# A mixture-of-experts layer: the output ring is credited ahead of the row scatters, and the last return plane is summed by PE

**Profile.** The page is one execution under the profiler, slowest core; times in us unless marked ns, Lnnn a source line. Parts: engine busy times, 40 slices in busy tenths (PEclk is TensorE's granted clock), DMA queues, the critical chain, the costliest instruction groups (busy, mean ns, idle before and its releaser), DMA issues.

```text
span 397.4 us, 8503 instructions
## 1 busy us (share of the span) xinstructions
PE 273.3 (69%) x1485; PEld 217.9 (55%) x1486; DVE 269.2 (68%) x732; ACT 170.4 (43%) x409; POOL 170.2 (43%) x194
## 2 busy tenths in 40 slices
PE   0003299778761000099999999997899999997791
PEld 0002174435660000088888888886678888886640
DVE  3899879946520000278888888886678888887676
ACT  1152344210231000056766676665566766675400
POOL 7034402267677777534443333343234333343200
PEclk9999999989967555589999999999999999999996
DMA  7992000025984333237456676777877485779955
GB/s 227 422 426 117 1 1 2 0 92 182 324 269 172 145 138 135 109 100 217 130 180 203 191 218 211 232 233 235 245 227 241 137 280 166 223 223 391 396 179 174
DMA packets 38412, 77.43 MB, mean 195 GB/s; under 512 B 6318, under 2 KB 23450, under 8 KB 36605
## 3 DMA queue, kind: packets, MB, share of 16 engines
q1 hardware_dynamic: 17308, 41.11, 31.0%
q10 hardware_dynamic: 12960, 16.23, 14.9%
q0 software_dynamic: 8128, 19.94, 13.4%
HBM read 47.71 MB, written 32.16 MB: 201 GB/s over the span
## 4 chain that ended last, share of the span: by engine, by line
PE 38%; issue 14%; DVE 11%; DMA 11%; POOL 9%; SPq 3%; DVEq 1%; ACT 1%; POOLq 0%; ACTq 0%
PE bank L1215 15%; PE bank L1254 14%; POOL xs L543 9%; PE bank L1240 4%; PE bank L1209 3%; DMA d_ring<-w_down 3%; DMA rows<-xs 3%; DMA xs<-xw,sidx 2%; DMA s_int<-ret 1%; DVE x L1033 1%; DVE gtop L846 1%; DVE x L1024 1%; SPq L400 1%; DMA early_c<-w_gu 1%; DVE gu_lo L348 1%
## 5 line engine op out<-in xcount | busy, mean ns | idle before, releaser
L553 POOL DMA_INDIRECT ret<-early,idx x84 | 81.5, 971 | 132.3 <-DVE early L1014 126.9
L1254 PE MATMUL bank<-d_ring,early_c 88*128 x336 | 89.6, 389 | 1.1 <-issue 0.7
L348 DVE TENSOR_TENSOR gu_lo<-early_c,gu_hi 128x704 fp32r<-128x704 f32 x87 | 76.8, 883 | 0.8 <-ACT gu_hi L344 0.6
L543 POOL DMA_INDIRECT xs<-xw,sidx x64 | 63.1, 985 | 27.4 <-issue 26.0
L1240 PE MATMUL bank<-ident,early_t 128*88 128x128 f32 x168 | 33.5, 281 | 53.8 <-DVE early_t L361 53.5
L344 ACT ACTIVATE gu_hi<-early_c 128x704 fp32r x87 | 68.0, 782 | 5.6 <-SPq L407 5.6
L670 ACT ACTIVATE early_c<-bank 88x256 f32<-88x256 f32 x84 | 32.1, 382 | 86.6 <-PE bank L1240 86.6
L1254 PEld LDWEIGHTS bank<-d_ring,early_c 88*128 88x128 f32 x336 | 58.5, 192 | 11.3 <-issue 5.0
L1215 PE MATMUL bank<-gu_hi,r_hi 128*128 128x352 f32 x170 | 62.5, 368 | 2.0 <-DVE r_lo L354 2.0
L1011 DVE SCALAR_TENSOR_TENSOR idx<-beyond,rows 128x1 int32 x84 | 13.2, 157 | 62.5 <-POOLq L557 49.9
L1215 PE MATMUL bank<-gu_hi,r_lo 128*128 128x352 f32 x170 | 55.5, 327 | 0.0
(11 more groups left out here) (231 smaller groups left out, 301.7 us busy)
## 6 DMA issues: line engine op xcount, KB each, us to landing
rows<-xs ACTq DMA_DIRECT2D x90, 176.0 KB
early_c<-w_gu SPq DMA_DIRECT2D x37, 352.0 KB
ret<-late SPq DMA_DIRECT2D x8, 1024.0 KB, 15.0
d_ring<-w_down SPq DMA_DIRECT2D x36, 176.0 KB
xc<-ret SPq DMA_DIRECT2D x2, 1024.0 KB, 7.2
s_int<-ret SPq DMA_DIRECT2D x2, 1024.0 KB, 9.4
ret<-early,idx POOLq DMA_INDIRECT x84
xc<-x SPq DMA_DIRECT2D x2, 512.0 KB, 4.2
```

The source lines that it names most:

```text
L348: v.tensor_tensor(gu_lo[:, b:b + 1, :], gu_ring[:, bass.ds(nth % R, 1), :], gu_hi[:, b:b + 1, :].bitcast(fp32), ALU.subtract).then_inc(glo ...
L543: pool.indirect_dma_start(out=xs, out_offset=bass.IndirectOffsetOnAxis(ap=sidx[:, c, at:at + 1], axis=0), in_=xw[:, c, :], in_offset=None, ...
L553: pool.indirect_dma_start(out=ret, out_offset=bass.IndirectOffsetOnAxis(ap=idx[:, place:place + 1], axis=0), in_=y[:, place, :], in_offset ...
L1254: ins = pe.matmul(OB[b][:, 0:H], iT[:, b, s, :], d_ring[:, place, s, :], start=(s == 0), stop=(s == 1))
```

**Timings so far.**

| | us |
|---|---|
| median of 3 runs (lowest, highest) | 399.45 (398.95, 399.61) |
| the profiled execution: its own time | 399.22 |
| its span, first to last instruction | 397.4 |
| PE busy in the span | 273.3 (69%) |
| DVE busy | 269.2 (68%) |
| ACT busy, POOL busy | 170.4, 170.2 (43% each) |
| the 64 scatters on POOL (L543), busy | 63.1 |
| the 84 sends on POOL (L553), busy | 81.5 |
| mean granted TensorE clock, as a share of full speed | 0.919 |

**Computes.**

```python
x = x + xattn(layernorm(x), ctx_2048)          # fp8 quantise-dequantise, then einsum
h = layernorm(x)
scores = sigmoid(h @ gate_w.T)                 # 64 experts in 8 groups
choice = scores + e_bias                       # top 4 groups, then top 8 experts
cw[t, e] = 2.5 * scores / sum(chosen scores)   # 0 where not chosen
for e in experts:                              # I = 176
    y += (silu(h @ Wg[e].T) * (h @ Wu[e].T)) @ Wd[e].T * cw[:, e:e+1]
out = x + y + (silu(h @ sg.T) * (h @ su.T)) @ sd.T
```

**Change tried.** The 24 opening credits of the output ring are given before POOL's waits for the scatters' inputs, so ahead of all 64 scatters. The buffers of the planes change order: plane 3, and so plane 6, goes to `xf`, plane 4, and so plane 7, to `s_int`. PE adds planes 0 to 2 into the four banks without closing the sums, and then, quarter by quarter as plane 7 arrives, adds that quarter to its bank with one more matmul. DVE adds planes 3 to 6 as before and then each bank once; the four additions of plane 7's quarters by DVE are gone, and SP stores a quarter after its bank's addition.

```diff
-        homes = [(xc, 2), (late, 1), (s_int_f, 1)]
+        homes = [(xc, 2), (late, 1)]
-        planes = [... for home, count in homes for n in range(count)] + [xf]
-        planes.append(early_b[:, :].rearrange("p (c h) -> p c h", c=C))
+        planes = [... for home, count in homes for n in range(count)]
+        planes += [xf] + [home[:, 0:PLANE].rearrange("p (c h) -> p c h", c=C) for home in (s_int_f, early_b)]
         back = planes + planes[PE_RANKS:PE_RANKS + TOPK - len(planes)]
...
+            pool.sem_inc(y_home, YRING)
             pool.wait_ge(xf_ok, C)
             pool.wait_ge(cw_ok, 1)
             pool.wait_ge(dest_ok, 1)
...
-            pool.sem_inc(y_home, YRING)
             pool.wait_ge(filled, TOPK * 16)
...
             for q in range(LAST):
-                v.wait_ge(low_ranks_ps, q + 1)
-                step(add_quarter(q, turned(q)))
-            for q in range(LAST):
-                v.wait_ge(final_in[q], 16)
-                if q == 0:
-                    settle()
-                add_quarter(q, back[TOPK - 1][:, q * CL:(q + 1) * CL, :]).then_inc(y_sum, 1)
+                v.wait_ge(bank_ranks_ps, q + 1)
+                add_quarter(q, turned(q)).then_inc(y_sum, 1)
...
             for q in range(LAST):
                 for k in range(PE_RANKS):
-                    ins = pe.matmul(bank[q][:, :], ident[:, :], back[k][...], start=(k == 0), stop=(k == PE_RANKS - 1))
-                ins.then_inc(low_ranks_ps, 1)
+                    pe.matmul(bank[q][:, :], ident[:, :], back[k][...], start=(k == 0), stop=False)
+            for q in range(LAST):
+                pe.wait_ge(final_in[q], 16)
+                pe.matmul(bank[q][:, :], ident[:, :], back[TOPK - 1][...], start=False, stop=True).then_inc(bank_ranks_ps, 1)
```

More of the change, by code:

```diff
@@ L216, in xattn_moe_kernel @@
         late = sb("late", [P, PLANE])
-        homes = [(xc, 2), (late, 1), (s_int_f, 1)]
-        planes = [home[:, n * PLANE:(n + 1) * PLANE].rearrange("p (c h) -> p c h", c=C) for home, count in homes for n in range(count)] + [xf]
-        planes.append(early_b[:, :].rearrange("p (c h) -> p c h", c=C))
+        homes = [(xc, 2), (late, 1)]
+        planes = [home[:, n * PLANE:(n + 1) * PLANE].rearrange("p (c h) -> p c h", c=C) for home, count in homes for n in range(count)]
+        planes += [xf] + [home[:, 0:PLANE].rearrange("p (c h) -> p c h", c=C) for home in (s_int_f, early_b)]
         back = planes + planes[PE_RANKS:PE_RANKS + TOPK - len(planes)]
@@ L262, in xattn_moe_kernel @@
         top_ok, top_ps, max_ok, max_ps, ranks_ok = (sem(n) for n in ("top_ok", "top_ps", "max_ok", "max_ps", "ranks_ok"))
-        low_ranks_ps, plane_sum = sem("low_ranks_ps"), sem("plane_sum")
+        bank_ranks_ps, plane_sum = sem("bank_ranks_ps"), sem("plane_sum")
         y_sum, done = sem("y_sum"), sem("done")
@@ L1264, in _ @@
                 for k in range(PE_RANKS):
-                    ins = pe.matmul(bank[q][:, :], ident[:, :], back[k][:, q * CL:(q + 1) * CL, :].rearrange("p c h -> p (c h)"),
-                                    start=(k == 0), stop=(k == PE_RANKS - 1))
-                ins.then_inc(low_ranks_ps, 1)
+                    pe.matmul(bank[q][:, :], ident[:, :], back[k][:, q * CL:(q + 1) * CL, :].rearrange("p c h -> p (c h)"),
+                              start=(k == 0), stop=False)
+            for q in range(LAST):
+                pe.wait_ge(final_in[q], 16)
+                pe.matmul(bank[q][:, :], ident[:, :], back[TOPK - 1][:, q * CL:(q + 1) * CL, :].rearrange("p c h -> p (c h)"),
+                          start=False, stop=True).then_inc(bank_ranks_ps, 1)
 def kernel(x, ctx_2048, L0_ffn_gate_w, L0_ffn_e_bias, L0_ffn_gate_proj, L0_ffn_up_proj, L0_ffn_down_proj,
```

**Outcome.** Run time went down by 11.4%.

The changed kernel takes 353.88 us (median of four executions, 351.95 to 355.39), against 399.2 us (four, 398.88 to 399.61): a ratio of 0.886 with a 95% interval of 0.881 to 0.891. The prediction was 356.0 us. The profiled execution has a span of 351.4 us against 397.4 us, so 46.0 us went.

A forecast was written before the change was run, and what follows sets the result against it. The credit's position in POOL's queue was taken to hold the expert loop. 397.4 - 43.8 (credit) + 1.3 (clock) + 0.8 (contention) - 1.5 (tail) = 354.2 us of span, plus 1.8 us: 356.0 us, range 352 to 362 us.

The forecast's parts named there:

- What bounds the kernel: Middle of the kernel: DVE waits 49.9 us at the loop's first result because POOL gives the ring's credits after 64 scatters.
- The gate: Early loop: ACT's request for tile 8's rows needs the fourth rank; tile 3 at about 129.4 us, gain 43.8 us.
- The clock: Tile 3, after PE stands some 5 us: lower clock adds 1.3 us, or none if 5 us are too short.
- Contention: Between 129 and 167 us, tiles share DMA engines with scatters: 0.8 us added, bounds 0 and 3 us.
- Scatters beside DVE: During the scatters, POOL writes descriptors beside DVE's subtraction L348: no slowdown, priced at nothing.
- rival (2): During the scatters: L348 holds every scatter 0.88 us, they end at 187 us, 10 us stall, 366 us; chance 0.04.
- The ring: Loop during the scatters: 24 places suffice; credit 25 at 172 to 174 us, tile 24 wants it at 184 us.
- A wait of DVE on L565: Loop after the opening credits: DVE waiting for POOL's returned credits would show the forecast wrong; no size given.
- Rival (1): Sends after the scatters cannot keep up: 384 us at 9.2 us landings, 419 us at 11 us; chance 0.06.
- The tail: From DVE's first plane to the end: PE takes over DVE's four quarter additions, -1.5 us, bounds -2.5 and +1.5 us.
- rival (3): Early loop: tile 8 needs only three ranks, ACT never stands, tile 3 at some 123 us, 348.5 us; chance 0.04.
- (4): Loop stays held until the scatters end by rows needing all ranks: 392 us; chance 0.04.

The follow-up runs named there:

- Experiment 1: The kernel before with only the early credit, without the tail's change: 355.79 us, ratio 0.8915.
- Experiment 8: The changed kernel with every request for rows from tile 6 on waiting for one rank more, at most eight: 362.28 us, ratio 0.9105.
- experiment 9: The changed kernel with the planes' buffers in the order s_int, early_b, xf: 355.76 us, ratio 0.888.
- experiment 4: The changed kernel run again, nothing altered: 353.11 to 357.24 us, ratio 0.890.
- experiment 5: The changed kernel with rows asked for five tiles ahead instead of six: 355.91 us, ratio 0.8948.
- experiment 6: The changed kernel with rows asked for four tiles ahead instead of six: 395.56 us, ratio 0.984.
- experiment 7: The changed kernel with DVE's two-input subtraction L348 replaced by a one-input multiplication with zero, leaving out the weights' low part: 350.38 us, ratio 0.880.
- experiment 3: The changed kernel with 16 places in the output ring instead of 24: 366.63 us, ratio 0.9192.
- experiment 2: The changed kernel with the credit moved back behind the scatters, leaving the tail's change alone: 396.33 us, ratio 0.9936.

**Why the prediction was right, point by point.**

**What bounds the kernel** was right: the credit's place in POOL's queue held the loop. Experiment 1 gives 43 us for that edit alone.

**The gate** was right in its mechanism and 1 us off in size: predicted tile 3 at 129.4 us, measured 128.42 us. Experiment 8 moves the announcement and the loop follows. ACT stood 2.33 us and not some 6, because it came to the request at 126 us and not at 122.5: the loop had begun 3.1 us later than in the kernel before. The step that was mis-sized is "after scatter 36 has been issued: 127.91 + 0.98". The announcement is not made by POOL's engine but by its sequencer, and the row of the kernel before that I didn't read says when:

```profile
L534 POOLq EVENT_SEMAPHORE  x1: 17/17/17, 125.4 to 125.4; - x1
```

That is 2.5 us before scatter 36 starts on the engine and 2.6 us after scatter 32, the last of the fourth rank, started (122.77 us): the wait for that scatter's landing is what ends last. Announcements 5, 6 and 7 were put 3.5 us too late in the same way (in the kernel before they came at 135.7, 146.0 and 156.3 us). In the changed kernel the fourth came at 127.8 us, because the scatters began 1.1 us later and four before scatter 33 were long; two errors of 2.4 and 3.5 us nearly cancelled. That tile 3 came within 1 us of the forecast is in part luck: in experiments 1 and 9 the announcement held nothing, and the late start of the loop put tile 3 at 128.3 and 128.2 us all the same.

**The clock** came out both ways. In the profiled execution the 1.3 us cost nothing: PE stood 1.76 us before the down projection of tile 2, and tile 4's `iT` followed 2.16 us after tile 3's, at full speed. In experiment 4, the same kernel, PE stood 3.44 us, the clock fell, and the next two tiles took 1.4 us more. So the price was right for one of the two, and the step that failed is one length of the stand, 5 us, for every execution: it depends on when the loop begins. The other outcome ("none, if 5 us are too short") was named. In experiment 8, after 13 us, the next two tiles took 3.5 us each, 2.4 us more in all than in the first execution.

**Contention** was sized well, 0.8 us against 1.1 us (tiles 3 to 19 took 39.0 us where they had taken 38.0), but for another reason. No row landed late. The pieces that got longer are DVE's register loads at the end of a quad:

```profile
L340 DVEq TENSOR_LOAD <-quad_tab x4: 606/849/1087, 129.7 to 159.3; - x4
```

Before, five of them took 595 to 606 ns. The four are some 1.0 us longer in all; that this is what delays the tiles was not tested. By tile 60 the loop had given back 2.9 us, more than the 0.8 us, and it is the kernel before's slow last tiles that make the balance small. And "six tiles (14 us) ahead" was a misreading of the code: it is about three tiles, 7 us, as experiments 5 and 6 show. It did no harm only because three were enough.

**Scatters beside DVE** were priced at nothing from one pair of rows, and that step is wrong. The scatter under way at 105.21 us had begun (at 104.98 us) before the subtraction, and the next began at 106.27 us, after the subtraction's end (106.09 us); a scatter is held if it begins inside. One coincidence in one order doesn't show the other order. The cost was 6 us at the scatters' end, which the ring had room for, and some 2 us at the gate: four of the long scatters (20, 21, 25 and 30) stand before scatter 33 and took 2.1 us more than usual, the fourth announcement was later by that, and ACT was waiting. In experiments 4 and 7 the loop began at the same time (`iT` of tile 0 at 114.74 us in both), and tile 3 came at 127.15 and 125.07 us, as far apart as the announcements; 0.7 us of that is scatter 5 of experiment 4. "Scatters more than 1.29 us apart" was one of the signs of being wrong, and it is there: rival (2) had the mechanism, not the place where it decides. I had leaned on the half of the Trainium skill's rule that agreed (SBUF — State Buffer, "Who interferes with whom"). The same section also says that a DVE instruction with two SBUF inputs contends with a GpSimd instruction that reads SBUF; a scatter reads its indices there, and the runs agree with that sentence: 0.98 us became up to 1.64 us, and the hold ends with the DVE instruction. Two inputs are not needed for it: in experiment 7 the instruction with one input held scatters too, for as long as it ran.

**The ring** held, with less room than argued. The first send started at 174.67 us, not at 167, because the scatters ended late. The returned credits have rows of their own (L565, all 80 of the changed kernel, first and last start):

```profile
L565 POOLq EVENT_SEMAPHORE  x80: 17/17/17, 180.0 to 330.5; - x80
```

Credit 25 came at 180.0 us, 5.3 us after the first send had started, and tile 24 took its place at 182.2 us. That is 2.2 us of slack instead of 10; in experiment 4 it was 5.6 us (175.9 and 181.5 us). With 16 places it was gone. A wait of DVE on L565 was a sign of being wrong, and the waits of the changed kernel name four, 2.9 us in all. They are not the ring's: each stands behind a register load (L340) of the same length (0.61, 0.60, 0.60 and 1.06 us), and the first is tile 23's, whose place is one of the 24 given at the start. Rival (1) needed a landing of 10 us throughout; POOL's longest wait for a send's landing was 1.2 us, for one sent 6.5 us before. The Trainium skill's estimate of 2.3 us (DMA: Bandwidth & Descriptors, section on the anatomy of a software-generated DMA) is a little under the 3.0 us of experiment 3 and well under the 5.3 us here; why that credit took longer is open.

**The tail** came out as predicted in the profiled execution, -1.7 us against -1.5 us, and that was luck in part. The step that was missing is PE's clock there. Of the nine profiled executions with the new tail, the first matmuls ran at the lower level in five (experiments 2, 3, 4, 6 and 7), with a tail of 17.4 to 17.7 us, and at full speed in four, with 15.6 to 16.9 us (16.3 us in the first). Both profiles with the old tail have PE at full speed, with its sums done 0.4 to 0.75 us before DVE asked for them, so what a lower clock would have cost there isn't shown.

**Rivals (3) and (4)** did not happen as told; experiment 8 shows that it is the rank count that holds tile 8. That ACT doesn't stand at all, rival (3)'s outcome, did happen in experiments 1 and 9, by the late start of the loop and without rival (3)'s gain.

**What to carry to other kernels.**

A wait of 50 us that one semaphore increment can remove is worth the distance to the next gate, and that gate must be found by walking every engine's order from the released instruction: here it was ACT's request for the rows of tile 8, made at the end of tile 2. Ask of both sides when they arrive: the gate and the engine that waits at it moved by some 3 and 6 us between the executions here, and only the later one counts. For the time of a semaphore event, read the row of the event itself on its sequencer, not the start of the engine's instruction beside it. Moving work from a DVE that ends last to a PE that has just been idle makes the end depend on PE's clock, so count that gain at both levels.

**What the runs showed of the hardware that I had not expected.**

- POOL's semaphore increments ran 2.5 us ahead of the scatter behind which they stand in the program (125.4 us against 127.91 us); the credit of experiment 3 came 2.6 us ahead of the fifth send (174.75 and 177.33 us).
- An indirect DMA on POOL that begins during a DVE instruction with two SBUF inputs (0.88 us), or during a one-input multiplication of 0.53 us, ends 0.85 to 0.87 us after that instruction's end; one that had begun 0.23 us before it was not held (0.98 us), and neither were a scatter of experiment 7 and a send of the changed kernel that began 0.01 us behind its start.
- DVE's register loads of 0.60 us took 0.61 to 1.09 us while scatters ran. With the shorter DVE instruction of experiment 7 they took 0.60 to 0.86 us; what they wait for is not settled.
- After 2.12 us of idleness PE's clock was at full speed in some executions of the same kernel (the first matmuls 1.96 us) and at the lower level in others (3.20 us). Within the loop it fell after a stand of 3.44 us (granted clock 0.51 in 130 to 132 us of experiment 4) and not after one of 1.76 us.
